# Two convolutions over eight images on one core: images written out without a barrier between them, the image buffer's row chunk outermost

## The chip, the cores and the metric

The kernel runs on one core of a Trainium2 chip. The metric is the device time of one launch in microseconds (us), the median of the runs. TensorE is called PE, its weight loads PEld, VectorE DVE, ScalarE ACT; SP is the queue that issues the DMAs.

## The reference, cut to what matters

`x` is (8, 512, 512, 16): eight images, height, width, 16 channels, in float32. Layer 0 adds to `x` a product over the height, done channel by channel after a DCT over the 16 channels; layer 1 adds a 3x3 convolution. Both start from a group norm with 8 groups of two channels over the whole image (`_gn`).

```python
def _L0_conv_ref(x, weight):
    M = dct_matrix(16)
    Ahat = jnp.einsum('Ddc,kc->Ddk', weight, M)
    Xhat = jnp.einsum('Ndnc,kc->Ndnk', x, M)
    Chat = jnp.einsum('Ddk,Ndnk->NDnk', Ahat, Xhat)
    return jnp.einsum('NDnk,kc->NDnc', Chat, M)

def _L1_conv_ref(x, filters, bias):
    out = jax.lax.conv_general_dilated(x, filters, (1, 1), 'SAME',
                                       dimension_numbers=('NHWC', 'HWIO', 'NHWC'))
    return out + bias

x = x + _L0_conv_ref(_gn(x), L0_conv_weight)
x = x + _L1_conv_ref(_gn(x), L1_conv_filters, L1_conv_bias)
```

## The kernel before, in words

One buffer, `Z` (16.8 MB of on-chip memory, one image), is used in place for all images. The 512 columns are cut into 64 groups (`NG`) of 8 columns with 16 channels, 128 values; the 512 rows into 4 chunks of 128. `Z` is declared as partition, group, 512: for a partition the four chunks of a group lie side by side, 128 float32 each (`Zx`, L127). `Zx`, `Z16` (the same bytes as float16 high and low parts) and `Zm` are views of it for the stages.

**Start.** The weight is loaded in 8 units of 8 groups (`load_natural`, L322: four DMAs of 512 KB a unit, one for a chunk; in memory a partition's piece is 4 KB in one run, in `Z` it goes to 8 groups, 512 B each). DVE reduces each unit to its largest value (L367). Then PE transposes and DCT-transforms the weight group by group (L426, L436), ACT and DVE split it in float16 parts, SP stores it as `a_split` in memory (L414) and after every 8 groups loads a unit of the first image over the used weight (L412, through L328), whose statistics DVE takes (L253). A block of its own does the forward transform of the first image.

**Forward transform** (`Forward`, L542), a group at a time: PE transposes (L560), ACT (even groups, L584) or DVE (odd, L599) subtracts the mean into the ring `xt`, PE multiplies with the scaled DCT (L569), ACT writes the high part into `Z` (L593) and DVE the low part (L608). The centred image is needed again as a residual: SP stores it pair by pair of groups to `x_transposed` (`keep`, L495, DMAs at L501). `xt` holds four pairs, so the centring of group 62 (pair 31) waits until pair 27 has landed (`wait_kept`, L531).

**An image** (`image`, L678) is one block with a program for each engine:
1. Products (L743 to L756): for channel k, 48 matmuls of 512 columns with the channel's part of the weight (`a_ring`, two slots, filled by `load_a`, L486, two DMAs of 512 KB). ACT (L849, L850) and DVE (L886, L887) copy the four banks back into `Z`. In this time SP loads the following image a second time for its statistics, in 8 units of 2 MB (`load_unit`, L305; L307) into `stage` and `xt`, with 16 KB in one run for each partition.
2. Way back (L759 to L780): four transposes a group (L765), a copy by ACT (L856), the inverse DCT on PE (L779), the residual added by DVE (L903), statistics (L897). A chain of small operations then gives scale, shift and the scaled filter taps.
3. Convolution in 34 steps (L799): ACT normalises groups (L866, L869), DVE makes the low part (L989), PE multiplies with the taps (L814, L823, L828), DVE writes the result to `out_stage` (L1007), SP stores it (L710). Beside it, where groups of `Z` are used up, SP loads the following image (L718, through L328), and from step 6 on PE runs two forward groups a step; the last ten groups (54 to 63) follow the last step. SP's order at the end: last store, wait for the last convolution product, `load_a` 0 and 1, then the pairs 27 to 31, then waits for everything it issued (L724 to L735).

`end_block` (L210) is a barrier of all engines that also sets all semaphores back to zero. It stands after each of the blocks of the start and after each image. Seven images run in a hardware loop, the eighth follows without one:

```python
        with nc.Fori(0, B - 1) as b:
            image(bass.ds(b, 1), bass.ds(b + 1, 1))
        image(slice(B - 1, B), None)
```

## Time and profile before

| | |
|---|---|
| median of 3 runs | 4061.59 us |
| the runs | 4053.65, 4061.59, 4063.03 us |
| the profiled execution | 4052.53 us, its span 4050.7 us |
| mean granted TensorE clock | 0.966 |
| PE, PEld busy | 3728.0 us (92%), 2640.3 us (65%) |
| DVE, ACT busy | 2477.3 us (61%), 1726.2 us (43%) |
| all DMA | 829.81 MB, mean 205 GB/s, 62.2% of 16 engines |

Times in rows are us from the start of the span unless marked ns. A busy PE is not PE at its peak: matmuls overlap, so the distance from one to the next says more than the time of one. The granted clock is told as a share of 2.4 GHz. "[4.12 <-DVE image L608]" behind a row says that the engine stood idle for 4.12 us before it and that this instruction ended the wait; "<-issue" means that the profile shows nothing that was waited for.

### The profile page before, as it was taken

How to read it: one execution, taken by the hardware profiler on the slowest of the kernel's cores; microseconds unless marked ns; L12 is line 12 of the kernel's file. 1: busy time of each engine (PE TensorE's matmuls, PEld its weight loads, DVE VectorE, ACT ScalarE, POOL GpSimd, SP SyncE). 2: the span in 40 equal slices, each digit the busy share in tenths (PEclk: the TensorE clock that was granted, in tenths of full speed). 3: DMA queues.
4: the chain of work that ended last, by engine and by line, in shares of the span. 5: the costliest groups of instructions: out<-in, count | busy, mean ns of one | idle time of the engine just before them, and what ended most of it. 6: DMA issues, size and time to landing. Idle time of an engine off the chain costs nothing. (4 is left out here: it accounts for less than half of the span.)

```text
span 4050.7 us, 100464 instructions
## 1 busy us (share of the span) xinstructions
PE 3728.0 (92%) x43494; PEld 2640.3 (65%) x43494; DVE 2477.3 (61%) x3895; ACT 1726.2 (43%) x2706; POOL 0.2 (0%) x4
## 2 busy tenths in 40 slices
PE   2699989899898998989898998989989899899989
PEld 1384469745795458944598446974579545894459
DVE  4763587446773487733976358744677348771296
ACT  2550257313672137611575025731367213761156
POOL 0000000000000000000000000000000000000000
PEclk9899999999999999999999999999999999999999
DMA  8976448765587546864388644876558754783334
GB/s 221 284 194 237 178 140 259 244 224 183 155 262 241 197 157 210 266 236 180 129 256 250 239 178 145 258 246 220 186 156 259 244 190 164 209 264 124 135 118 156
DMA packets 522997, 829.81 MB, mean 205 GB/s; under 512 B 31888, under 2 KB 330896, under 8 KB 498960
## 3 DMA queue, kind: packets, MB, share of 16 engines
q1 hardware_dynamic: 519952, 822.82, 62.2%
q8 instruction: 359, 5.88, 0.6%
q14 instruction: 126, 1.03, 0.1%
q10 hardware_dynamic: 2560, 0.08, 0.0%
HBM read 537.58 MB, written 285.21 MB: 203 GB/s over the span
## 5 line engine op out<-in xcount | busy, mean ns | idle before, releaser
L752 PE MATMUL banks<-image,arena 128*128 128x512 f16 x6144 | 1345.3, 382 | 46.0 <-issue 39.0
L752 PEld LDWEIGHTS banks<-image,arena 128*128 128x128 f16 x6144 | 604.6, 99 | 784.9 <-issue 72.7
L886 DVE COPY image<-banks 128x512 f32<-128x512 f32 x128 | 88.5, 692 | 927.1 <-PE banks L752 927.1
L814 PE MATMUL banks<-taps_hi,arena 128*128 128x96 f16 (+2 forms) x9216 | 603.8, 204 | 49.8 <-DVE stage L1007 26.1
L849 ACT ACTIVATE image<-banks 128x512 f32<-128x512 f32 x128 | 76.5, 598 | 1256.2 <-PE banks L752 1256.2
L569 PE MATMUL banks<-dct_scaled,transposed 128*128 128x128 f32 x4096 | 551.2, 279 | 30.5 <-DVE image L608 30.3
L814 PEld LDWEIGHTS banks<-taps_hi,arena 128*128 128x128 f16 x9216 | 533.8, 100 | 57.1 <-issue 49.8
L814 PE MATMUL banks<-taps_lo,arena 128*128 128x96 f16 (+2 forms) x4608 | 551.8, 204 | 0.0
L569 PEld LDWEIGHTS banks<-dct_scaled,transposed 128*128 128x128 f32 x4096 | 506.8, 195 | 32.3 <-issue 32.3
L989 DVE TENSOR_TENSOR arena<-image,arena 128x512 f16<-128x512 f32 x512 | 353.6, 693 | 284.4 <-ACT image L869 284.0
L779 PE MATMUL banks<-transposed,idct_scaled 128*128 128x512 f32 x1024 | 522.2, 594 | 0.0
L856 ACT ACTIVATE transposed<-banks 128x512 f32<-128x512 f32 x512 | 304.1, 597 | 350.1 <-PE banks L765 350.1
L608 DVE TENSOR_TENSOR image<-banks,image 128x512 f16<-128x512 f32 x512 | 354.0, 691 | 131.2 <-ACT image L593 130.5
L765 PEld LDWEIGHTS banks<-constants,image 128*128 128x128 f32 x2048 | 254.9, 141 | 272.4 <-issue 256.9
L866 ACT ACTIVATE arena<-image,small 128x512 f16<-128x512 f32 x512 | 412.7, 806 | 44.2 <-PE banks L828 34.9
L593 ACT ACTIVATE image<-banks 128x512 f16<-128x512 f32 x512 | 304.9, 597 | 248.8 <-PE banks L569 248.8
L869 ACT ACTIVATE image<-image,small 128x512 f32<-128x512 f32 x512 | 410.6, 802 | 0.0
L1007 DVE SCALAR_TENSOR_TENSOR stage<-banks,small 128x1024 f32<-128x1024 f32 (+2 forms) x304 | 334.8, 1110 | 70.4 <-PE banks L828 70.3
L897 DVE BATCH_NORM_STATS2 y_stats<-image 128x6 f32<-128x512 f32 x512 | 349.0, 683 | 0.0
L560 PE MATMUL banks<-constants,image 128*128 128x128 f32 x2048 | 319.7, 279 | 13.4 <-issue 7.0
L823 PE MATMUL banks<-taps_hi,arena 64*128 64x96 f16 (+2 forms) x4608 | 320.3, 200 | 5.7 <-issue 5.7
L814 PEld LDWEIGHTS banks<-taps_lo,arena 128*128 128x128 f16 x4608 | 323.1, 100 | 0.0
(105 smaller groups left out, 4309.9 us busy)
## 6 DMA issues: line engine op xcount, KB each, us to landing
image<-in_x SPq DMA_DIRECT2D x256, 512.0 KB, 6.8
arena<-a_split SPq DMA_DIRECT2D x256, 512.0 KB, 4.2
x_transposed<-transposed SPq DMA_DIRECT2D x512, 256.0 KB, 4.5
out<-stage SPq DMA_DIRECT2D x240, 512.0 KB, 4.5
arena<-x_transposed SPq DMA_DIRECT2D x72, 1024.0 KB, 4.8
stage<-in_x SPq DMA_DIRECT2D x28, 2048.0 KB, 8.2
transposed<-in_x SPq DMA_DIRECT2D x28, 2048.0 KB, 7.8
stage<-x_transposed SPq DMA_DIRECT2D x56, 1024.0 KB, 4.8
```

The costliest lines, as they stand in the source:

```text
L560: last = nc.tensor.transpose(self.t_bank(g)[:, c * P:(c + 1) * P], Zx[:, g, c, :], cst["ident"])
L569: last = nc.tensor.matmul(self.p_bank(g)[:, c * P:(c + 1) * P], f_rows(g)[:, r, h * P:(h + 1) * P], dct_r[:, :], start=True, stop=True)
L608: nc.vector.tensor_tensor(f_part(g, 1), self.p_bank(g).rearrange("p (c w) -> p c w", c=CHUNKS), f_part(g, 0), ALU.subtract).then_inc(f_lo, 1)
L752: last = nc.tensor.matmul(bank, a_ring[:, k % 2, c, w_part, o * P:(o + 1) * P], Z16[:, :, c, x_part, k, :], start=(c == 0 and w_part == 0 ...
L779: nc.tensor.matmul(ps[:, AHEAD + g % 4, :], idct_s[:, :], xt[:, g % XTS, :], start=True, stop=True).then_inc(b_product, 1)
L814: nc.tensor.matmul(banks[r][:, at * C:(at + hi - lo) * C], h_ring[:, g % HSLOTS, s, u, at_row:at_row + P], t_part[:, r, lo * C:hi * C], st ...
L823: nc.tensor.matmul(banks[0][:, at * C:(at + hi - lo) * C], h_ring[lower, g % HSLOTS, s, u, at_row - 1:at_row - 1 + P], t_part[lower, 2, lo ...
L866: nc.scalar.activation(h_ring[:, g % HSLOTS, 0, :, 1:PAIRS + 1], Z[:, g, :].rearrange("p (u i) -> p u i", u=2), ACT.Identity, bias=h_shift ...
L869: nc.scalar.activation(Z[:, g, :], Z[:, g, :], ACT.Identity, bias=h_shift, scale=h_scale).then_inc(c_norm, 1)
L897: t.done(nc.vector.bn_stats(ystat[:, g, :], Z[:, g, :]))
L989: nc.vector.tensor_tensor(h_ring[:, g % HSLOTS, 1, :, 1:PAIRS + 1], Z[:, g, :].rearrange("p (u i) -> p u i", u=2), h_ring[:, g % HSLOTS, 0 ...
L1007: last = nc.vector.scalar_tensor_tensor(out_stage[:, n % STAGES, rows.start * w * C:rows.stop * w * C] .rearrange("p (w k) -> p w k", k=C) ...
```

## The change

1. The loop is gone: the eight images are written out one after another, and there is no barrier between them. Semaphores are no longer set back; `past` keeps for each how far it was counted by the images before, and `reach` waits for that plus what the image needs. Where the barrier ordered things, waits take its place: SP waits for the stores of the last image before it loads statistics unit 0, and for the kept pairs before unit 1; PE waits for the last `c_out` and for the forward transform.
2. Product 0 of an image after the first is made in two halves of 32 groups, the second behind the last forward group. Product 15 is made in two halves as well, each with its own copies; four transposes of the way back (two before) stand ahead of the wait for the second half's copies.
3. SP at the end of an image: pairs 27 and 28, `load_a` 0, pairs 29 and 30, `load_a` 1, pair 31, with no wait for them.
4. `Z` is declared as partition, chunk, group, 128. A load then writes one run of 4 KB for each partition; what reads a whole group (L866, L869, L897, L903, L989) meets four runs of 128; the products read 8 float16 at every 512 B in place of every 2048 B.

The core of the diff; the remaining lines turn `wait_ge(s, n)` into `reach(..., s, n)`.

```diff
-        Z = sb("image", [P, NG, BANK])
-        Zx = Z[:, :, :].rearrange("p g (c w) -> p g c w", c=CHUNKS)
-        Z16 = Z[:, :, :].bitcast(FP16).rearrange("p g (c s k n) -> p g c s k n", c=CHUNKS, k=C, s=2)
-
-        Zm = Z[:, :, :].rearrange("p g (h u r k n) -> p g h u r k n", h=HALVES, u=2, r=2, k=C)
+        Z = sb("image", [P, CHUNKS, NG, P])
+        Zx = Z[:, :, :, :].rearrange("p c g w -> p g c w")
+        Z16 = Z[:, :, :, :].bitcast(FP16).rearrange("p c g (s k n) -> p c g s k n", k=C, s=2)
+
+        Zm = Z[:, :, :, :].rearrange("p (h u) g (r k n) -> p g h u r k n", h=HALVES, r=2, k=C)
+        Zh = Z[:, :, :, :].rearrange("p (u h) g i -> p g u h i", u=2)
...
+        past = {s.num: 0 for s in sems}
+
+        def reach(eng, of, n):
+
+            eng.wait_ge(of, past[of.num] + n)
...
-                eng.dma_start(Zx[:, 8 * i:8 * (i + 1), c, :], part.rearrange("p (g n) -> p g n", g=8))\
+                eng.dma_start(Z[:, c, 8 * i:8 * (i + 1), :].rearrange("p g n -> p (g n)"), part)\
                    .then_inc(arrived[i], 16)
...
+        def image_of(g):
+            return Zh[:, g, :, :, :]
...
-        def image(b, following):
+        def image(b, following, first):
...
+                    if not first:
+                        for r in range(STAGES):
+                            reach(sp, stored[r], 0)
                     if following is not None:
                         load_unit(sp, x[following], 0)
+                    if not first:
+                        for i in range(XTS // 2):
+                            reach(sp, xt_kept[i], 0)
+                    if following is not None:
                         load_unit(sp, x[following], 1)
...
                     if following is not None:
-                        sp.wait_ge(c_product, STEPS)
-                        load_a(sp, 0)
-                        load_a(sp, 1)
+                        for k in range(2):
+                            for _ in range(2):
+                                keep(sp, kept)
+                                kept += 1
+                            reach(sp, c_product, STEPS)
+                            load_a(sp, k)
                         while kept < NG // 2:
                             keep(sp, kept)
                             kept += 1
-                        all_kept(sp)
-                        for i in range(2):
-                            sp.wait_ge(a_in[i], A_LOADED * (C // 2))
...
+                        elif not first:
+                            reach(pe, a_in[k], 0)
+                        if k == 0 and not first:
+                            reach(pe, c_out, 0)
+                            reach(pe, f_lo, -(NG // 2))
+                            m_products(k, EARLY)
+                            reach(pe, f_lo, 0)
+                            m_products(k, LATE).then_inc(m_product, 1)
+                        elif k == C - 1:
+                            m_products(k, EARLY).then_inc(m_product, 1)
+                            m_products(k, LATE).then_inc(m_product, 1)
+                        else:
+                            m_products(k, WHOLE).then_inc(m_product, 1)
...
-                    pe.wait_ge(m_act, C)
-                    pe.wait_ge(m_dve, C)
-                    b_transpose(0)
-                    b_transpose(1)
+                    reach(pe, m_act, C)
+                    reach(pe, m_dve, C)
+                    for g in range(AHEAD):
+                        b_transpose(g)
+                    reach(pe, m_act, C + 1)
+                    reach(pe, m_dve, C + 1)
...
-            end_block()
-
-        with nc.Fori(0, B - 1) as b:
-            image(bass.ds(b, 1), bass.ds(b + 1, 1))
-        image(slice(B - 1, B), None)
+            image_done(following is None)
+
+        for b in range(B):
+            image(slice(b, b + 1), slice(b + 1, b + 2) if b + 1 < B else None, b == 0)
+        end_block()
```

## Rows read from the trace of the kernel before

**Rows 1.** DVE's timeline, L1007: start, length; first and last of 21 steps

```profile
606.75 1.28 DVE L1007 SCALAR_TENSOR_TENSOR stage<-banks,small 128x1024 f32<-128x1024 f32 x1
...
727.55 1.28 DVE L1007 SCALAR_TENSOR_TENSOR stage<-banks,small 128x1024 f32<-128x1024 f32 x1
```

**Rows 2.** PE's timeline at the first and at the last crossing between two images

```profile
772.17 3.31 PE L569 MATMUL banks<-dct_scaled,transposed 128*128 128x128 f32 x16 [4.12 <-DVE image L608]
781.89 18.30 PE L752 MATMUL banks<-image,arena 128*128 128x512 f16 x73 [6.41 <-issue]
...
3659.78 3.75 PE L569 MATMUL banks<-dct_scaled,transposed 128*128 128x128 f32 x16 [4.42 <-DVE image L608]
3666.27 18.91 PE L752 MATMUL banks<-image,arena 128*128 128x512 f16 x79 [2.74 <-PEq L212]
```

**Rows 3.** waits of the whole span: us in total, times, longest us

```profile
ACT transposed L584 <- DMA x_transposed<-transposed: 30.1, 7, 4.8
```

**Rows 4.** timelines of DVE and ACT ahead of the first crossing: two centrings

```profile
756.90 0.74 DVE L599 TENSOR_SCALAR transposed<-banks,small 128x512 f32<-128x512 f32 x1
...
770.13 0.69 ACT L584 ACTIVATE transposed<-banks,small 128x512 f32<-128x512 f32 x1 [4.10 <-DMA x_transposed<-transposed]
```

**Rows 5.** SP's timeline ahead of the first crossing: DMAs by line, time until issued

```profile
759.42 2.03 SPq L490 DMA_DIRECT2D arena<-a_split  x4
761.55 12.43 SPq L501 DMA_DIRECT2D x_transposed<-transposed  x10
```

**Rows 6.** one stretch: busy us of PE, PEld, DVE, ACT, POOL; PEclk, DMA, GB/s

```profile
785.00:786.00 1.00, 1.00 (x4) 0.29 (x2) 0.00 (x0) 0.00 (x0) 0.00 (x0) 0.50 0.92 393
```

**Rows 7.** PE's timeline from the last product of an image to the way back

```profile
939.67 10.52 PE L752 MATMUL banks<-image,arena 128*128 128x512 f16 x48
951.66 1.50 PE L765 MATMUL banks<-constants,image 128*128 128x128 f32 x12 [1.47 <-DVE image L887]
```

**Rows 8.** DVE's timeline at the start: first, last weight unit, last statistics

```profile
12.06 4.42 DVE L367 TENSOR_REDUCE small<-image 128x1 f32<-128x4096 f32 x1 [10.79 <-DMA image<-in_L_conv_weight]
...
64.10 4.42 DVE L367 TENSOR_REDUCE small<-image 128x1 f32<-128x4096 f32 x1 [2.33 <-DMA image<-in_L_conv_weight]
...
196.48 4.84 DVE L253 BATCH_NORM_STATS2 x_stats<-image 128x6 f32<-128x512 f32 x8 [6.87 <-DMA image<-in_x]
```

**Rows 9.** SP's timeline in the weight's transform: first and last of eight loads

```profile
89.83 4.52 SPq L328 DMA_DIRECT2D image<-in_x  x4
...
185.98 5.26 SPq L328 DMA_DIRECT2D image<-in_x  x4
```

**Rows 10.** the chain that ended last, one step of the eighth image's convolution

```profile
3945.85 2.19 PE banks L814 x54
```

**Rows 11.** DMA, packets, MB, share: windows 1-57, 759-775, 787-792, 96-185 us

```profile
q1 hardware_dynamic: 30174, 15.78, 111.7%
...
q1 hardware_dynamic: 2241, 4.67, 86.7%
...
x_transposed<-transposed SPq DMA_DIRECT2D x10, 256.0 KB, 7.1
arena<-a_split SPq DMA_DIRECT2D x4, 512.0 KB, 5.4
...
q1 hardware_dynamic: 144, 2.10, 99.5%
...
q1 hardware_dynamic: 34266, 27.33, 104.5%
```

**Rows 12.** DVE's groups by shape, 320 to 760 us: busy us, mean ns

```profile
L897 DVE BATCH_NORM_STATS2 y_stats<-image 128x6 f32<-128x512 f32 x64 | 43.6, 683 | 0.0
...
L608 DVE TENSOR_TENSOR image<-banks,image 128x512 f16<-128x512 f32 x55 | 38.0, 691 | 6.8 <-ACT image L593 6.7
L903 DVE TENSOR_TENSOR image<-banks,arena 128x512 f32<-128x512 f32 x36 | 24.7, 687 | 0.2
...
L303 DVE BATCH_NORM_STATS2 x_stats<-stage 128x6 f32<-128x512 f32 x32 | 19.3, 677 | 0.0
```

More of the change, by code:

```diff
@@ L100, with __init__ @@
 class Tally:
-    def __init__(self, sem):
-        self.sem, self.n = sem, 0
+    def __init__(self, sem, before=0):
+        self.sem, self.before, self.n = sem, before, before
     def done(self, instruction):
@@ L265, in x_means @@
             t.done(nc.vector.tensor_copy(t8a, x_mv[:, :, 0]))
-            assert t.n == X_MEANS
+            assert t.n - t.before == X_MEANS
         def x_moments(dve, t):
-            dve.wait_ge(x_pe, 1)
+            reach(dve, x_pe, 1)
             t.done(nc.vector.tensor_tensor(dev8, t8a, ps[:, SMALL, 0:8], ALU.subtract))
@@ L274, in x_moments @@
             t.done(nc.vector.tensor_tensor(t8b, sq8, x_mv[:, :, 1], ALU.add))
-            assert t.n == X_MOMENTS
+            assert t.n - t.before == X_MOMENTS
         def x_scales(dve, t):
@@ L673, in forward_groups, with image_done, add @@
             return range(min(max(F_EVERY * (n - F_AT), 0), NG), upto)
+        Y_ALL = Y_TAPS + 1
+        SLOT_BLOCKS = [len(range(q, NB, QUADS)) for q in range(QUADS)]
+        SLOT_STORES = [len(range(r, STEPS, STAGES)) for r in range(STAGES)]
+        def image_done(last):
+            def add(n, *of):
+                for one in of:
+                    past[one.num] += n
+            add(C + 1, m_product, m_act, m_dve)
+            add(NG, b_transposed, b_copied, b_product, b_sum, c_norm, c_lo)
+            add(STEPS, c_product, c_out)
+            add(Y_ALL, y_dve)
+            add(3, y_pe)
+            add(1, y_act, x_moved)
+            add(2, pads_zero)
+            for q in range(QUADS):
+                add(RESTAGED * SLOT_BLOCKS[q], restage_in[q])
+            for r in range(STAGES):
+                add(16 * SLOT_STORES[r], stored[r])
+            add(A_LOADED * (C // 2), *a_in)
+            if not last:
+                add(NG, f_transposed, f_product, f_hi, f_lo)
+                add(NG // 2, f_even, f_odd)
+                add(X_LOADED, *x_in)
+                add(16 * UNITS // 2, *stat_loaded)
+                add(X_DONE, x_dve)
+                add(2, x_pe)
+                add(1, x_act)
+                add(KEPT * (NG // XTS), *xt_kept)
         LOAD_AT = {min(n for n in range(STEPS) if split_goal(n) >= 8 * (i + 1)): i for i in range(UNITS)}
         STAT_AT = {1 + 3 * i // 2: i for i in range(UNITS)}
-        def image(b, following):
+        WHOLE, EARLY, LATE = slice(0, NG), slice(0, NG // 2), slice(NG // 2, NG)
+        def image(b, following, first):
             with nc.Block() as block:
@@ L846, in _ @@
                 def _(act):
-                    for k in range(C):
-                        act.wait_ge(m_product, k + 1)
-                        nc.scalar.activation(*m_copy(k, 0), ACT.Copy)
-                        nc.scalar.activation(*m_copy(k, 1), ACT.Copy).then_inc(m_act, 1)
+                    for k in range(C - 1):
+                        reach(act, m_product, k + 1)
+                        nc.scalar.activation(*m_copy(k, 0, WHOLE), ACT.Copy)
+                        nc.scalar.activation(*m_copy(k, 1, WHOLE), ACT.Copy).then_inc(m_act, 1)
+                    for i, part in enumerate((EARLY, LATE)):
+                        reach(act, m_product, C + i)
+                        nc.scalar.activation(*m_copy(C - 1, 0, part), ACT.Copy)
+                        nc.scalar.activation(*m_copy(C - 1, 1, part), ACT.Copy).then_inc(m_act, 1)
                     if following is not None:
-                        act.wait_ge(x_dve, GROUPS * UNITS)
+                        reach(act, x_dve, GROUPS * UNITS)
                     for g in range(NG):
@@ L888, in _ @@
                         if following is not None and k in STAT_AT:
                             x_unit_stats(dve, tx, STAT_AT[k])
+                    for i, part in enumerate((EARLY, LATE)):
+                        reach(dve, m_product, C + i)
+                        nc.vector.tensor_copy(*m_copy(C - 1, 2, part))
+                        nc.vector.tensor_copy(*m_copy(C - 1, 3, part)).then_inc(m_dve, 1)
                     if following is not None:
                         x_means(dve, tx)
-                    t = Tally(y_dve)
+                    t = Tally(y_dve, past[y_dve.num])
@@ L927, in _ @@
                     t.done(nc.vector.bn_aggr(y_mv, ystat[:, :, :].rearrange("p g s -> p (g s)")[:, 6 * Y_EARLY - 3:]))
[L928 to L929 removed]
+                    assert t.n - t.before == Y_MEAN
+                    reach(dve, y_pe, 1)
                     t.done(nc.vector.tensor_tensor(y_dev, mean_p, ps[:, SMALL, 0:1], ALU.subtract))
@@ L950, in _ @@
                     t.done(nc.vector.tensor_scalar(h_shift, y_mean, h_scale, -1.0, ALU.mult, ALU.mult))
-                    assert t.n == Y_SHIFT
+                    assert t.n - t.before == Y_SHIFT
                     t.done(nc.vector.tensor_scalar(y_sd, y_var[:, 0:1], h_scale, XSCALE, ALU.mult, ALU.mult))
@@ L972, in _ @@
                                                        ALU.mult, ALU.mult))
-                    assert t.n == Y_SCALED
+                    assert t.n - t.before == Y_SCALED
                     dve.wait_ge(t.sem, t.n)
@@ L977, in _ @@
                     t.done(nc.vector.tensor_tensor(taps_lo[:, :, :], taps_s[:, :, :], taps_hi[:, :, :], ALU.subtract))
-                    assert t.n == Y_TAPS
-                    dve.wait_ge(y_pe, 3)
+                    assert t.n - t.before == Y_TAPS
+                    reach(dve, y_pe, 3)
                     t.done(nc.vector.tensor_copy(out_shift, ps[:, SMALL, 272:272 + C]))
```

240 lines of the change are left out of this document (123 added, 117 removed).

## The prediction

> **What bounds the kernel now.** I read the granted clock and the 40 slices first, then the slowest stage of an image by its step times, then PE's timeline wherever PE stood idle between stages, then the DMA queues. An image goes through three stages, and PE sets all three: the 16 channel products (L752), the way back to pixels (L765, L779), and the convolution with the next image's forward transform beside it. In the convolution the steps follow each other every (727.55 - 606.75)/20 = 6.04 us, none of the 20 off by a hundredth [rows 1], whether a load of x is under way or not; so the busy DMA engines there cost nothing, and faster loads will buy nothing there. What can be won lies between the stages and ahead of the first image.
>
> *Between two images* [rows 2]. PE ends the products of group 61 at 772.17 - 4.12 = 768.05, stands still for 4.12 us, does the last two groups by 775.48 and stands still again for 6.41 us until the first L752 of the next image at 781.89: 13.8 us for two groups of work. The first wait goes back to ACT, whose centring of group 62 waited for a DMA, here 4.10 us until 770.13 [rows 4] and 30.1 us in the seven crossings [rows 3]: it needs slot 3 of the transposed ring, whose content (pair 27) had to be kept first. Pair 27 was centred at 756.90 + 0.74 [rows 4], but SP first waited for the last convolution product, issued four loads of a_split and came to the pairs at 761.55 [rows 5]. The second stall holds the barrier, the semaphore clearing and the jump back. The last crossing has no jump back, and there the stall is 2.74 us [rows 2]. After it the granted clock is 0.50, the lower of its two levels, still in the slice from 785 to 786 [rows 6]. At 10.52/48 = 219 ns for a product [rows 7], the 73 products in 18.30 us [rows 2] should have taken 16.0: the clock costs 2.3 us.
>
> *From the products to the way back* PE waits 1.47 us for the last copies [rows 7], 11.8 us over eight images.
>
> *Ahead of the first image* DMA is the limit: the weight's eight units are reduced 52.04/7 = 7.43 us apart [rows 8], and the loads of x in the weight's transform come (185.98 - 89.83)/7 = 13.74 us apart [rows 9]. The last unit is waited for until 196.48, 10.5 us after its issue began [rows 8].
>
> **The change, part by part.**
>
> **1. No barrier, no loop, pairs before a_split, product 0 in halves.** SP now does, after the last store, pairs 27 and 28 (four DMAs), the wait on the last convolution product, a_split 0 (two), pairs 29 and 30, a_split 1, pair 31, and only then the next image's two statistics loads, behind new waits for the stores and the pairs. Ten pair DMAs took 12.43 us to issue [rows 5], so 1.24 each; the four of a_split 2.03, so 0.5 each. From 759.4, pair 27 is issued by 761.9, pair 28 by 764.4, a_split 0 by 765.4. In the whole tail pair DMAs landed 7.1 us after their issue and a_split's 5.4 [rows 11]; pair 27 now has no a_split before it, so I give it the same 5.4: its second half is issued from 760.6 and there at 766.0, just when ACT asks for the slot (770.13 - 4.10). a_split 0, its second half issued from 764.9, is there at about 770.3. PE ends group 61 at 768.05 and needs about 2.3 us for two more groups (1.06 each and a little of the chain): 770.4. So PE and a_split meet; I charge 0.5 us. The early half of product 0, 48 matmuls of 256 columns, is 5.2 us long and covers the time in which ACT copies and DVE subtracts (0.69 us) the last group [rows 12]. a_split 1 is there by about 777, product 1 is due at 781. The statistics loads queue behind pair 31 and its landing, thus at 773 to 777 against 781.4 before: nothing is late behind them, and the load of a_split 2 behind them waits for product 0 anyway. If that cover were gone, a wait for a_split 1 would take its place, 1 us for each us of delay.
> Gain with a jump back: 13.84 - 2.3 - 0.5 = 11.0, and 2.3 for the clock: 13.3, six times: 80. Last crossing: 3666.27 - (3659.78 - 4.42) = 10.9, less 2.8, and 18.91 - 79 x 0.219 = 1.6 for the clock: 9.7. **Together 90 us.** Bounds: 60 (the first stall stays as a wait on a_split) and 98 (nothing charged).
>
> **2. Product 15 in halves, four transposes ahead.** The copies of the early half run beside the late half; the first four transposes need only the early half; the late copies end below them. The 1.47 us goes: 11.8 us. Each split product has 48 more matmuls, each with the fixed part 219 - 213 = 6 ns (512 columns at 2.4 GHz are 213): 0.28 us, 15 times, 4 us. That the weight load hides under 256 columns is shown by 54 matmuls of 96 columns in 2.19 us [rows 10], 41 ns each with a weight load each. **Net 8 us** (0 to 12).
>
> **3. The image with the chunk outermost.** (a) A load of x or of the weight has 128 pieces of 4 KB in place of 1024 of 512 B. Packets cost [rows 11]: 16 x 56 x 1.117/30174 = 33 ns for 523 B, 16 x 16 x 0.867/2241 = 99 ns for 2.08 KB, 16 x 5 x 0.995/144 = 553 ns for 14.6 KB. Between the last two a KB costs 36 ns, so 4 KB cost about 171 ns: 383 GB/s on 16 engines, where the weight came at 15.78 MB in 56 us, 282. A unit of 2.1 MB then takes 5.4 us, above DVE's 4.42 for its reduction [rows 8]: 7 x (7.43 - 5.4) = 14 us. In the transform's period the a_split stores cost what they did: 16 x 89 x 1.045 = 1488 engine-us less 24 x 1024 x 0.033, over 55 stores, is 12.2 each. A period is then 8 x 12.2 + 512 x 0.171 = 185 engine-us, 11.1 us at the same share: 7 x (13.74 - 11.1) = 18 us, and 3 at the last unit. **Together 35 us.** Bounds: 0 (see the rival) and 50.
> (b) ACT and DVE meet the image in four runs of 128. DVE's addition with four runs took 691 ns [rows 12], that with two 687; statistics over 256 runs of two 677, over one run 683. I take 0; were every such operation on the path, 4 ns x 512 are 2 us for each of them. (c) PE's products read 16 B at every 512 B where they read 16 B at every 2048 B. The trace has no such row; the excess over 213 ns could vanish (6 x 6144 = 35 us of gain) or grow to where PE is bound by its reads, which no row bounds; the cold clock's floor, 427 ns for 512 columns, is the farthest I can name. I take 0, as the piece is as long and 219 is so near the floor. (d) SP's load issues get shorter: hidden, as steps are PE's.
>
> **Sum.** 90 + 8 + 35 = 133 us against the profiled 4052.53: 3919.5. The median of the runs shown, 4061.59, stands 9 above it (two executions near 4053, two near 4062); I put the forecast in the middle of both, **3924**.
>
> **The rivals.**
> *Loads no faster.* The fast windows also differ in reading memory that lies together, while a load of x takes 4 KB from every second image row; if that sets 282 GB/s, 35 us are missing: **3959**. For it: no window of this trace has the two apart. Against: four times as much in a packet, 2.08 KB for 523 B, cost 99 ns and not 132, which a fixed part for each packet explains. Chance 0.12. The Trainium skill, "DMA: Bandwidth & Descriptors", Specifications, comes out here too: it has line rate from 512 B on, so longer pieces would gain nothing. By that the sum is 98 in place of 133; the trace agrees only if the reading order, and not the piece, explains the 282.
> *a_split takes the barrier's place.* It is issued behind four pair DMAs in a full queue, and my two times meet within half a us. If it lands 4.5 us late, 7 x 4.5 plus a cold clock again, 7 x 1.9: **3969**. Chance 0.08.
> *PE reads the image slower (ends slower than before).* L752 alone: 6144 products; from 133/6144 = 22 ns each the whole gain is eaten. At 40 ns, 246 - 133: **4170**. For it: L752 is the largest term and its step changes by four. Against: 16 B runs already stream at 219. Chance 0.05.
> *It changes little*, each stall returning as another: **4055**. Against: the stalls are PE's own and the work that would fill them is not shorter. Chance 0.02.
>
> **How the numbers follow.** Forecast 0.73. Low end: 4052.5 less (98 + 12 + 50), 3892, and a few us for a product nearer its floor: 3888. High end: the two rivals above the forecast, 3969, and the higher runs' offset: 3972. Faster than by 0.3% (12 us, about what a measurement of this kernel can tell): 0.73 + 0.12 + 0.08 = 0.93; same 0.02; slower 0.05.
>
> **What would show it.** Right: PE idle between the last forward product and L752 under 2 us and the clock at 1.00 there; no wait of ACT for a DMA before group 62; L765 after L752 without idle; weight reductions 5 to 6 us apart; loads at 11 us in the transform; steps still at 6.04 us; L752 at 219 ns. Wrong: reductions still 7.4 us apart (loads); L752 waiting for arena<-a_split (second rival); product times over 225 ns (third).

## The result, and the profile after

The changed kernel takes 3957.47 us (median of 4 runs, 3953.83 to 3965.28) against 4062.14 us for the kernel before beside it (4 runs): ratio 0.9749, 95% interval 0.973 to 0.9769. By medians 104.7 us are gone. The profiled executions lie 87.2 us apart (spans 4050.7 and 3963.5), because the one shown ahead was among the quicker runs of its kernel and the one after is the longest of its own. All stage times below come from these two spans, so they add up to 87.2.

| mean over the seven images that have a successor, us | before | after |
|---|---|---|
| start of the span to the first product of image 0 | 300.45 | 275.30 |
| 16 products | 168.33 | 167.15 |
| last product to the way back | 1.47 | -0.16 (they overlap) |
| way back and the chain of small operations | 94.58 | 94.33 |
| convolution: first tap matmul to the start of the last DVE step | 192.92 | 196.59 |
| from there to the end of the last forward product | 17.66 | 12.46 |
| from there to the next image's first product | 5.87 | 2.02 |

An image is 8.5 us shorter, seven times 59; the start gives 25.2 and the eighth image 2.9. One row has the other sign: the convolution became 3.7 us longer, 26 us over seven images.

The head of the page, the line of the load queue, and PE's waits (line waited for, us in total, times, longest). Before, the load queue showed 519952 packets for the same 822.82 MB:

```profile
span 3963.5 us, 100745 instructions
...
PE 3713.5 (94%) x44214; PEld 2704.6 (68%) x44214; DVE 2480.3 (63%) x3911; ACT 1726.3 (44%) x2722; POOL 0.2 (0%) x4
...
q1 hardware_dynamic: 261904, 822.82, 60.2%
```

```profile
PE banks L891 <- issue: 14.3, 19, 2.1
PE banks L808 <- PEq L726: 14.1, 7, 2.7
...
PE banks L905 <- issue: 12.6, 15, 2.8
PE banks L900 <- issue: 8.7, 12, 2.2
```

"issue" is idle time for which the profile shows nothing that was waited for. L891, L900 and L905 are the tap matmuls (before: L814, L823, L828). They hold 35.6 us of it in 46 stalls. The kernel before had 15.2 us of it in its convolution stage, forward transposes (L560) included:

```profile
PE banks L560 <- issue: 7.0, 7, 1.1
...
PE banks L823 <- issue: 5.7, 8, 1.3
...
PE banks L828 <- issue: 2.5, 5, 0.8
```

The first crossing to the next image, in the timelines of PE and then of SP. They answer to [rows 2, 5]:

```profile
744.50 1.13 PE L582 MATMUL banks<-dct_scaled,transposed 128*128 128x128 f32 x8 [0.17 <-DVE image L621]
745.83 1.13 PE L582 MATMUL banks<-dct_scaled,transposed 128*128 128x128 f32 x8 [0.20 <-DVE image L621]
749.68 5.54 PE L808 MATMUL banks<-image,arena 128*128 128x256 f16 x34 [2.73 <-PEq L726]
```

```profile
735.58 3.89 SPq L508 DMA_DIRECT2D x_transposed<-transposed  x4
739.52 1.74 SPq L497 DMA_DIRECT2D arena<-a_split  x2
741.38 3.92 SPq L508 DMA_DIRECT2D x_transposed<-transposed  x4
745.34 1.52 SPq L497 DMA_DIRECT2D arena<-a_split  x2
746.97 1.88 SPq L508 DMA_DIRECT2D x_transposed<-transposed  x2
749.61 0.34 SPq L314 DMA_DIRECT2D stage<-in_x  x1
```

The wait for pair 27 is gone: forward groups now follow each other without the 4.12 us of [rows 2], and ACT has no wait for x_transposed left. But 2.73 us remain between the last forward product (its end is 746.96) and the first half product, and what ends them is an instruction of PE's own sequencer, L726, the opening line of the image's block. SP's next program begins at 749.61, within a tenth of a microsecond of PE's. The engines leave the block together. At the last crossing, the one that had no jump back before, 1.83 us are left where [rows 2] had 2.74:

```profile
3581.93 0.27 PE L808 MATMUL banks<-image,arena 128*128 128x256 f16 x1 [1.83 <-PEq L726]
```

The granted clock after it (us, busy us of PE, PEld, DVE, ACT, POOL, then PEclk, DMA share and GB/s):

```profile
750.00:751.00 1.00, 1.00 (x12) 0.89 (x10) 0.00 (x0) 0.00 (x0) 0.00 (x0) 1.00 0.99 358
751.00:752.00 1.00, 1.00 (x7) 0.71 (x5) 0.00 (x0) 0.00 (x0) 0.00 (x0) 0.51 0.99 389
...
754.00:755.00 1.00, 1.00 (x9) 0.82 (x8) 0.00 (x0) 0.00 (x0) 0.00 (x0) 0.78 0.99 426
755.00:756.00 1.00, 1.00 (x12) 0.90 (x10) 0.00 (x0) 0.00 (x0) 0.00 (x0) 1.00 1.03 442
```

The lower level (0.50, that is 1.2 GHz) still comes, for some 3.3 us. It comes after three of the seven crossings: the 16 products of the next image then take 167.7 to 167.8 us, and 166.16 after the four others.

From the products to the way back, PE's timeline; L840 begins before the last product's row has ended, where [rows 7] had 1.47 us:

```profile
441.83 1.80 PE L808 MATMUL banks<-image,arena 128*128 128x256 f16 x15
443.47 1.91 PE L840 MATMUL banks<-constants,image 128*128 128x128 f32 x16
```

At the start, the first and the last weight unit in DVE's timeline [rows 8], and the first and the last load of x in SP's [rows 9]:

```profile
11.43 4.42 DVE L374 TENSOR_REDUCE small<-image 128x1 f32<-128x4096 f32 x1 [10.17 <-DMA image<-in_L_conv_weight]
...
48.33 4.42 DVE L374 TENSOR_REDUCE small<-image 128x1 f32<-128x4096 f32 x1 [0.44 <-DMA image<-in_L_conv_weight]
```

```profile
74.32 2.07 SPq L335 DMA_DIRECT2D image<-in_x  x4
...
163.35 2.12 SPq L335 DMA_DIRECT2D image<-in_x  x4
```

Units come (48.33 - 11.43)/7 = 5.27 us apart, before 7.43. Periods of the weight's transform are (163.35 - 74.32)/7 = 12.72 us, before 13.74. The four DMAs of a load are issued in 2.1 us where they took 4.5 to 5.3 [rows 9].

Last, the convolution. The first load beside the image in SP's timeline, and DVE's steps across it, which answer to [rows 1]:

```profile
559.97 2.93 SPq L335 DMA_DIRECT2D image<-in_x  x4
```

```profile
570.55 1.28 DVE L1089 SCALAR_TENSOR_TENSOR stage<-banks,small 128x1024 f32<-128x1024 f32 x1 [1.66 <-PE banks L905]
...
640.66 1.28 DVE L1089 SCALAR_TENSOR_TENSOR stage<-banks,small 128x1024 f32<-128x1024 f32 x1
646.70 1.28 DVE L1089 SCALAR_TENSOR_TENSOR stage<-banks,small 128x1024 f32<-128x1024 f32 x1
653.43 1.28 DVE L1089 SCALAR_TENSOR_TENSOR stage<-banks,small 128x1024 f32<-128x1024 f32 x1
```

Most steps still last 6.04 us (640.66 to 646.70), but here and there one is longer (6.73 to 653.43), and PE's timeline has a stall without a visible cause in each of these, 1.89 us in the step that DVE waited for at 570.55:

```profile
569.30 0.21 PE L900 MATMUL banks<-taps_lo,arena 64*128 64x96 f16 x1 [1.89 <-issue]
...
1045.68 0.21 PE L905 MATMUL banks<-taps_lo,arena 64*128 64x96 f16 x1 [2.81 <-issue]
```

A stall can cost more than its length: behind the one that ended at 569.30 the granted clock falls too; behind the longer one it stays at 1.00.

```profile
571.00:572.00 1.00, 1.00 (x7) 1.00 (x5) 0.84 (x1) 0.34 (x1) 0.00 (x0) 0.50 0.28 98
```

What marks these places is a count. Stretches from one stall to the next, with the columns of the windows above: PE's matmuls plus its weight loads make 510 and 513.

```profile
1503.90:1513.94 10.04, 8.06 (x255) 7.68 (x255) 7.71 (x17) 7.56 (x12) 0.00 (x0) 1.00 0.72 253
1975.50:1986.22 10.72, 8.65 (x257) 8.28 (x256) 8.20 (x19) 7.77 (x12) 0.00 (x0) 1.00 0.88 317
```

With PE's waits for semaphores counted as well, all 35 stalls of 0.3 us and more lie whole multiples of 256 instructions apart, to within two instructions. In the kernel before, the stalls come in pairs 256 apart. So in these traces PE stalls only at fixed places of its program, 256 instructions apart, and only at some of them. The Trainium skill, "Runtime: NRT & Kernel Launch", section Instruction fetch mechanics, says that an engine's code is refilled by its sequencer through a DMA queue in 16 KiB blocks of 256 instructions, and calls the crossing "mostly hidden". The spacing agrees; q8, the instruction queue in the profile, moved 5.77 MB in 352 packets, 16.4 KB each, and 352 blocks of 256 are what PE's 90215 instructions fill. "Hidden" does not hold here: single crossings cost up to 2.81 us.

The trace times these packets, and so shows what ends the stalls. Take the longest. SP issued a load of x from 1034.68 on (first row). PE passed the fixed place 256 instructions ahead of the stall at 1038.89. From 1038.90 to 1043.30 q8 moved nothing. Its one packet in the window from 1043 to 1044 (second row) began at 1043.40 and took 0.95 us, 5.9% of that microsecond on 16 engines. PE went on at 1045.68:

```profile
1034.68 2.13 SPq L335 DMA_DIRECT2D image<-in_x  x4
```

```profile
q8 instruction: 1, 0.02, 5.9%
```

All 46 stalls end so, 1.09 to 1.56 us after a packet of q8 has landed. The packet starts late; it does not take longer. For the 35 longer stalls it began 2.0 to 5.4 us after PE had passed the place 256 instructions ahead, in the median 4.0, and took 0.95 us. In 33 of the 35 a load of x was on its way in that time.

### The profile page after: what moved, and what is told of

The parts are those of the page before. It is cut to its first block and busy times, and to the rows that moved or that the text cites. A ratio compares the mean times of both kernels' runs of the same rounds, so it can differ in the third digit from the quotient of the medians.

```text
span 3963.5 us, 100745 instructions
## 1 busy us (share of the span) xinstructions
PE 3713.5 (94%) x44214; PEld 2704.6 (68%) x44214; DVE 2480.3 (63%) x3911; ACT 1726.3 (44%) x2722; POOL 0.2 (0%) x4
## 3 DMA queue, kind: packets, MB, share of 16 engines
q1 hardware_dynamic: 261904, 822.82, 60.2%
q8 instruction: 352, 5.77, 0.6%
## 5 line engine op out<-in xcount | busy, mean ns | idle before, releaser
L808 PE MATMUL banks<-image,arena 128*128 128x512 f16 (+1 forms) x6864 | 1336.2, 358 | 18.3 <-PEq L726 14.1
L808 PEld LDWEIGHTS banks<-image,arena 128*128 128x128 f16 x6864 | 673.9, 98 | 679.9 <-issue 22.6
L891 PE MATMUL banks<-taps_hi,arena 128*128 128x96 f16 (+2 forms) x9216 | 608.3, 205 | 56.8 <-DVE stage L1089 23.6
L891 PEld LDWEIGHTS banks<-taps_hi,arena 128*128 128x128 f16 x9216 | 535.2, 100 | 66.0 <-issue 58.7
L891 PE MATMUL banks<-taps_lo,arena 128*128 128x96 f16 (+2 forms) x4608 | 553.3, 205 | 4.8 <-issue 4.8
L582 PE MATMUL banks<-dct_scaled,transposed 128*128 128x128 f32 x4096 | 542.8, 276 | 2.6 <-DVE image L621 2.6
L582 PEld LDWEIGHTS banks<-dct_scaled,transposed 128*128 128x128 f32 x4096 | 498.6, 192 | 4.9 <-issue 4.9
L840 PEld LDWEIGHTS banks<-constants,image 128*128 128x128 f32 x2048 | 254.8, 141 | 252.7 <-issue 250.7
L621 DVE TENSOR_TENSOR image<-banks,image 128x512 f16<-128x512 f32 x512 | 354.2, 692 | 105.5 <-ACT image L606 104.7
L891 PEld LDWEIGHTS banks<-taps_lo,arena 128*128 128x128 f16 x4608 | 323.4, 100 | 5.0 <-issue 4.8
L905 PE MATMUL banks<-taps_hi,arena 64*128 64x96 f16 (+2 forms) x4608 | 321.5, 200 | 5.0 <-issue 5.0
L900 PE MATMUL banks<-taps_hi,arena 64*128 64x96 f16 (+2 forms) x4608 | 321.3, 200 | 5.1 <-issue 5.1
```

The costliest lines, as they stand in the source:

```text
L582: last = nc.tensor.matmul(self.p_bank(g)[:, c * P:(c + 1) * P], f_rows(g)[:, r, h * P:(h + 1) * P], dct_r[:, :], start=True, stop=True)
L621: nc.vector.tensor_tensor(f_part(g, 1), self.p_bank(g).rearrange("p (c w) -> p c w", c=CHUNKS), f_part(g, 0), ALU.subtract).then_inc(f_lo, 1)
L808: last = nc.tensor.matmul(bank, a_ring[:, k % 2, c, w_part, o * P:(o + 1) * P], Z16[:, part, c, x_part, k, :], start=(c == 0 and w_part == ...
L891: nc.tensor.matmul(banks[r][:, at * C:(at + hi - lo) * C], h_ring[:, g % HSLOTS, s, u, at_row:at_row + P], t_part[:, r, lo * C:hi * C], st ...
L900: nc.tensor.matmul(banks[0][:, at * C:(at + hi - lo) * C], h_ring[lower, g % HSLOTS, s, u, at_row - 1:at_row - 1 + P], t_part[lower, 2, lo ...
L905: last = nc.tensor.matmul(banks[1][:, at * C:(at + hi - lo) * C], h_ring[upper, g % HSLOTS, s, u, at_row + 1:at_row + 1 + P], t_part[upper ...
```

## The experiments

Three questions were open. **Theory 1**: what is left of the stall between images is a meeting of all engines at the close of each image's block, and so the early half of product 0 covers nothing; rival: it is a late transfer or late work. **Theory 2**: the loads in 4 KB pieces hold up PE's next code and so lengthen the convolution; rivals: the number of loads, or written-out code, does it. **Theory 3**: the order of SP's issues, not the missing barrier, ended the wait for pair 27.

All runs in one table. "Stalls" is the sum of the "issue" waits of PE in the convolution stage of all eight images, forward products included; "tail and gap" are the last two rows of the first table. The expectations count stalls of 0.3 us and more only, by which the changed kernel has 33.5. The columns from "start" on come from one profiled execution of each kernel.

| kernel | median us | ratio, 95% interval | start | convolution | stalls | tail and gap |
|---|---|---|---|---|---|---|
| before | 4062.14 | 1 | 300.5 | 192.9 | 15.2 | 23.5 |
| after | 3957.47 | 0.9749 (0.973 to 0.9769) | 275.3 | 196.6 | 35.6 | 14.5 |
| one_block | 3940.33 | 0.9709 (0.9688 to 0.9731) | 274.2 | 195.8 | 30.9 | 12.5 |
| product0_whole | 3958.44 | 0.9752 (0.9736 to 0.9768) | 272.6 | 195.5 | 27.5 | 14.6 |
| one_eighth_loads | 3918.21 | 0.9649 (0.9633 to 0.9665) | 276.5 | 190.2 | 0.7 | 14.4 |
| unrolled_old_layout | 3968.73 | 0.978 (0.9759 to 0.9801) | 298.9 | 193.9 | 18.8 | 14.5 |
| loop_new_layout | 4052.27 | 0.9986 (0.9976 to 0.9997) | 275.2 | 196.8 | 32.3 | 23.5 |
| pieces512 | 3961.74 | 0.9759 (0.9736 to 0.9782) | 299.2 | 192.8 | 16.3 | 14.4 |
| pieces2k | 3953.45 | 0.9735 (0.9719 to 0.9752) | 278.2 | 194.5 | 27.0 | 14.5 |
| spaced4k | 3954.16 | 0.9745 (0.9727 to 0.9763) | 275.2 | 193.9 | 20.6 | 15.3 |
| old_sp_order | 3998.36 | 0.9846 (0.983 to 0.9862) | 273.4 | 196.6 | 35.3 | 19.5 |
| ob_images512 | 3915.19 | 0.9646 (0.963 to 0.9663) | 273.5 | 191.8 | 10.1 | 12.4 |

**One block for all images (one_block).** Every engine's program holds all eight images; the waits stay. What the block's close had ordered beside them needs one wait: statistics unit 1 goes into a buffer that the last forward products read.

```diff
-            with nc.Block() as block:
+            programs = {}
...
+        with nc.Block() as block:
+            def written_out(name):
+                def program(eng):
+                    for b in range(B):
+                        images[b][name](eng)
+                        image_done(b + 1 == B)
...
                             reach(sp, xt_kept[i], 0)
+                        reach(sp, f_product, 0)
```

> The changed kernel with all eight images in one block, so that no block closes between images; SP waits for the last forward product before statistics unit 1. Theory 1 (the close of an image's block still makes all engines meet, and that is what PE's 1.8 to 2.7 us ahead of product 0 is): PE goes from the last forward product to product 0 within 0.5 us, the clock stays at 1.00, crossings are 2 us shorter and the products up to 2 us: 3930 to 3940 us. Rival (PE waits there for a_split 0): the 1.8 us stay, now as a wait for arena<-a_split, and the time stays at 3957. Second rival (the first half finds the engines busy elsewhere): PE starts early but ACT and DVE are late with the copies, 3950.

Measured: 17 us less than the changed kernel, at the upper end of what theory 1 said. PE's timeline and the clock at the first crossing of this kernel (L816 is its product line):

```profile
744.82 1.13 PE L582 MATMUL banks<-dct_scaled,transposed 128*128 128x128 f32 x8 [0.20 <-DVE image L621]
745.79 12.59 PE L816 MATMUL banks<-image,arena 128*128 128x256 f16 x105
```

```profile
745.00:746.00 1.00, 1.00 (x10) 0.99 (x10) 0.69 (x1) 0.27 (x2) 0.00 (x0) 1.00 1.06 408
746.00:747.00 1.00, 1.00 (x12) 0.89 (x10) 0.38 (x1) 0.59 (x1) 0.00 (x0) 1.00 1.06 389
747.00:748.00 1.00, 1.00 (x12) 0.90 (x10) 0.37 (x2) 0.00 (x0) 0.00 (x0) 1.00 1.14 389
```

The half product starts before the last forward product's row ends, DVE and ACT write the last group beside it, and the clock stays at 1.00. The clock holds at all seven crossings: the 16 products behind each take 166.16 to 166.18 us. Only now does the early half cover what it was meant to cover. Its waits show the a_split rival as well, with what it really costs, 1.4 us in two crossings:

```profile
PE banks L816 <- DMA arena<-a_split: 1.4, 2, 1.1
```

**Product 0 in one piece (product0_whole).** The same question from the other side.

```diff
-                            reach(pe, f_lo, -(NG // 2))
-                            m_products(k, EARLY)
                             reach(pe, f_lo, 0)
-                            m_products(k, LATE).then_inc(m_product, 1)
+                            m_products(k, WHOLE).then_inc(m_product, 1)
```

> The changed kernel, with product 0 of every image made in one piece, behind the wait for the last forward group. Theory 1 (each image's block still closes with a meeting of all engines, so the early half has nothing left to cover): the gap to the next image's first product stays at 1.8 to 2.1 us, and the median at 3957, within 5 us either way. Rival (the early half covers the writing of the last group, as was predicted): the gap grows by 1 to 2.5 us, seven times, and the median to 3965 to 3975.

Measured: 3958.44, within 1 us of the changed kernel, with a gap of 2.16 us where that has 2.02. While the block closes between two images, halving product 0 is worth nothing. Theory 1 stands.

**The layout undone, the rest kept (unrolled_old_layout), and the layout alone in the kernel before (loop_new_layout).** The declaration of `Z`, its views and what reads whole groups are set as in the other kernel, as in the diff ahead.

```diff
-        Z = sb("image", [P, CHUNKS, NG, P])
...
-        Z16 = Z[:, :, :, :].bitcast(FP16).rearrange("p c g (s k n) -> p g c s k n", k=C, s=2)
...
+        Z = sb("image", [P, NG, BANK])
```

(In the kernel, the view `Z16` of the new layout ends in p g c s k n, as here; the diff ahead of the prediction has p c g.)

> The changed kernel with the image buffer as before (partition, group, 512), so that loads write 512 B pieces. Theory 2 (the PE stalls without a visible cause in the convolution, some 33 us in all, come with the loads in 4 KB pieces): the convolution stage of an image goes from 196.6 back to 193 us, the stalls fall to some 11 us, and the start costs 25 us more: about 3955 to 3960 us. Rival (the stalls come with the code being written out): stage at 196.6, start 25 us more, 3982 us.

> The kernel before, with its loop and barriers, and only the image buffer's layout changed. Theory 2 (stalls come with 4 KB pieces): start 25 us shorter, convolution stage 196.6 in place of 193 in seven images, crossings as before or 1 us shorter: 4055 to 4062 us. Rival (stalls come with the written-out code): start 25 us shorter and nothing else: 4037 us.

Measured: taking the layout back costs 11.3 us; putting it alone into the kernel before gains 0.14% (4052.27 against 4058.53 beside it). Both show the same two halves: the start is 24 to 25 us shorter with the new layout, and the convolution 2.7 to 3.9 us longer, seven times. The stalls go with the layout (32.3 in the loop, 18.8 without it in written-out code). That the code is written out is not the cause. Neither median is in its range: 3968.73 for 3955 to 3960, where the stalls fell to 17.8 us by the expectations' count and not to 11, and 4052.27 for 4055 to 4062.

**Loads in pieces of 512 B and of 2 KB in the new layout (pieces512, pieces2k).** The first splits each DMA of a load in two that take every other group, so no piece is longer than 512 B while the two together still read the same memory; the second cuts it into two halves of four groups.

```diff
+                for odd in range(2):
+                    to = Z[:, c, 8 * i:8 * (i + 1), :].rearrange("p (a two b) n -> p two a (b n)", two=2, b=1)
+                    of = part.rearrange("p (a two w) -> p two a w", two=2, w=1 * P)
+                    eng.dma_start(to[:, odd, :, :], of[:, odd, :, :]).then_inc(arrived[i], 16)
```

> The changed kernel with its layout, but each load of a chunk as two DMAs of every other 512 B piece, so that only the size of the pieces is as before (and the number of DMAs double). Theory 2: stalls fall to some 11 us, convolution stage 193, start as before: 3955 to 3960. Rival (layout as the engines meet it, or written-out code): stage stays at 196.6, 3982. If the start alone moves by 25 us, that shows that the start's gain is the piece size and not the order in which memory is read.

> The changed kernel with each load of a chunk as two DMAs of 2 KB pieces. Theory 2a (amount queued at once): start almost as with 4 KB (weight units 5.5 to 5.7 us apart), stalls as with 4 KB since as much is queued nearly as fast: 3957 to 3962. Theory 2b (size of the piece): stalls in between, some 20 us, stage 194.5: 3945 to 3952.

The weight's first and last reduction in DVE's timeline of pieces512:

```profile
12.02 4.42 DVE L376 TENSOR_REDUCE small<-image 128x1 f32<-128x4096 f32 x1 [10.76 <-DMA image<-in_L_conv_weight]
...
63.49 4.42 DVE L376 TENSOR_REDUCE small<-image 128x1 f32<-128x4096 f32 x1 [2.59 <-DMA image<-in_L_conv_weight]
```

(63.49 - 12.02)/7 = 7.35 us: with the layout kept, the old speed is back. So the start's gain is the length of the piece; the number of DMAs is not it, as 2 KB pieces, with as many, keep most of it (278.2). The convolution answers the other way: 192.8, 194.5 and 196.6 us for 512 B, 2 KB, 4 KB. The stalls are 16.3, 27.0 and 35.6 us, but kernels that load alike differ among themselves: the five with 4 KB in one burst have 27.5 to 35.6, the four with 512 B beside the images 10.1 to 18.8. By its stalls, then, 512 B is told from 4 KB, and 2 KB is not. Both medians are a little above what the piece's size was expected to give (3961.74 for 3955 to 3960, 3953.45 for 3945 to 3952). Over all, the three are within 9 us of each other: what the start gains the convolution gives back.

**The same 4 KB pieces, not in one burst (spaced4k).** One DMA of a load beside each of four stores in place of four together.

```diff
                                 reach(sp, c_lo, 8 * (LOAD_AT[n] + 1))
-                                load_natural(sp, x[following], LOAD_AT[n], x_in)
                             store(n, w0, w1)
+                            for at, i in LOAD_AT.items():
+                                if following is not None and at <= n < at + CHUNKS:
+                                    load_natural(sp, x[following], i, x_in, (n - at,))
```

> The changed kernel with 4 KB pieces, but the four DMAs of a load one a step, each behind the step's store, in place of four at once. Theory 2a (a fetch of PE's code waits behind the amount that is queued at once, 2 MB issued in 2.1 us): stalls fall to some 12 us, convolution stage 193, 3930 to 3937 us. Theory 2b (a fetch waits behind the single large piece on each DMA engine, however few are queued): stalls stay near 33 us, stage 196, 3957.

Measured: stalls of 20.6 us, where the kernels with the burst have 27.5 to 35.6, and a convolution 2.7 us shorter, at the same piece and the same number of bytes. Some of it comes back in the tail, 13.47 for 12.46 us, as the last loads come later, and the median moves by 3 us only, less than the runs of a kernel differ. It lies between the two forecasts. So how much is queued at a time counts beside the piece; neither alone explains the 35.6.

**An eighth of the bytes (one_eighth_loads).** The same 32 DMAs at the same places, each with one of its eight groups; the other seven keep what stood there, so this kernel's output is another.

```diff
-                eng.dma_start(Z[:, c, 8 * i:8 * (i + 1), :].rearrange("p g n -> p (g n)"), part)\
+                eng.dma_start(Z[:, c, 8 * i:8 * i + n, :].rearrange("p g n -> p (g n)"), part[:, 0:n * P])\
...
-                                load_natural(sp, x[following], LOAD_AT[n], x_in)
+                                load_natural(sp, x[following], LOAD_AT[n], x_in, 1)
```

> The changed kernel, with each in-loop load of x into the image buffer cut to the first of its eight groups (one piece of 512 B for a partition in place of one of 4 KB, the same 32 DMAs at the same places; the other seven groups of a unit keep what stood there, so images 2 to 8 are computed from other numbers). Theory 2 (PE's next code comes late because it stands behind the loads' data): PE's stalls without a visible cause in the convolution fall from 33.5 us over seven images to 5 to 12, the first convolution product to the last step from 196.6 us to 192 to 193, the median from 3957 to 3925 to 3935. Rival (the stalls come from PE's program itself or from the number of loads issued, not from their bytes): stalls stay at 25 us or more, the stage at 195.5 or more, the median at 3950 to 3962.

PE's waits of this kernel: all that is left of "issue" in the span,

```profile
PE banks L905 <- issue: 0.4, 2, 0.2
PE banks L900 <- issue: 0.3, 1, 0.3
```

and DVE's steps over the same stretch, 6.04 us each:

```profile
577.87 1.28 DVE L1089 SCALAR_TENSOR_TENSOR stage<-banks,small 128x1024 f32<-128x1024 f32 x1
...
698.67 1.28 DVE L1089 SCALAR_TENSOR_TENSOR stage<-banks,small 128x1024 f32<-128x1024 f32 x1
```

(698.67 - 577.87)/20 = 6.04. The stalls vanish, the convolution is 190.2 us, and the median falls by 39. It is below what was expected (3925 to 3935), because the kernel before, too, loses time to its loads here: its convolution is 2.7 us longer than this one. The loads' bytes cause the stalls; shown. And what they hold up is PE's code: for the 35 blocks that came late in the changed kernel, the packet of q8 begins here 1.5 us (median, at most 2.1) after PE has passed the place 256 instructions ahead, where it was 4.0 there; the 0.95 us that it takes are the same. Whether it waits behind the loads in a DMA engine, at the memory or at a port is not shown.

**SP's old order at the end of an image (old_sp_order).**

```diff
-                        for k in range(2):
-                            for _ in range(2):
-                                keep(sp, kept)
-                                kept += 1
-                            reach(sp, c_product, STEPS)
-                            load_a(sp, k)
+                        reach(sp, c_product, STEPS)
+                        load_a(sp, 0)
+                        load_a(sp, 1)
```

> The changed kernel with SP's order at the end of an image as before: wait for the last convolution product, a_split 0 and 1, then pairs 27 to 31. Theory 3 (half of the crossing's gain is that pair 27 no longer waits behind a_split): ACT waits some 4 us for a DMA before group 62 again and PE's clock falls, a crossing is 4 to 5 us longer: 3985 to 3992 us. Rival (with the barrier's clearing and the jump gone the pairs land in time anyway): 3957.

Measured: 41 us slower than the changed kernel, more than the 28 to 35 expected. The wait is back in PE's list with the size that ACT's had in [rows 3]:

```profile
PE banks L582 <- DVE image L621: 29.6, 7, 5.0
```

The tail is 17.61 us again. Theory 3 stands: of the change's gain this is the largest single part. Whether it gives as much with the barrier in place was not run.

**What both causes suggest (ob_images512).** One block for all images, 4 KB pieces for the weight and the first image, where DMA sets the pace, and 512 B pieces beside the images, where PE does.

```diff
+                if not fine:
+                    eng.dma_start(Z[:, c, 8 * i:8 * (i + 1), :].rearrange("p g n -> p (g n)"), part)\
+                       .then_inc(arrived[i], 16)
+                    continue
+                for odd in range(2):
...
-                                load_natural(sp, x[following], LOAD_AT[n], x_in)
+                                load_natural(sp, x[following], LOAD_AT[n], x_in, True)
```

> All eight images in one block, loads in 4 KB pieces for the weight and the first image, in 512 B pieces (two DMAs of every other piece) for the following images. If the gain of the start and the loss in the convolution are both due to the size of the pieces, and the crossing's gain is independent of it: start as with 4 KB (first product at 274 to 276 us), convolution stage 193 us in place of 196 in seven images, crossings as in one block: 3940 - 7 x 3 = 3915 to 3922 us, faster than both kernels. Rival (the stalls come from the written-out code's own fetches and fell by chance in the other run): 3940.

Measured: 3915.19 us (3910.94 to 3919.85), ratio 0.9646 (0.963 to 0.9663), 42 us below the changed kernel. It beats both kernels, as was expected.

## Why the prediction came out as it did

The sign and the range were right, and the forecast of 3924 was 33 us too low. The range held in part by luck: its high end came from the a_split rival, which did not come, and not from the loss that did, which had no term. That 3957 lies beside the 3959 of loads that are no faster is chance as well, since the loads are faster. Of the signs of being right, the steps at 6.04 us and the loads at 11 us failed, the clock at 1.00 at three of seven crossings, and the idle time under 2 us at two. By the spans, 133 us were summed up and 87 came. The shortfall lies in three terms:

- **Part 1, the crossing.** Pairs ahead of a_split did what was said: the wait for pair 27 is gone, a_split lands as PE needs it, and the tail is 5.2 us shorter. What failed is "the early half of product 0 covers the time in which ACT copies and DVE subtracts the last group". The change removes the barrier and the loop but keeps one block for each image, and each close is a meeting of all engines (one_block, product0_whole). So PE still stands still for 1.8 to 2.7 us, and in some images the clock falls again, where no stall and no cold clock were counted. What went from the second stall is mostly the jump back: without it the gap was 2.74 us already, and is 1.83. With it, the six stalls of 6.0 to 6.7 us all ended 1.39 to 1.58 us after a packet of PE's code had landed. Parts 1 and 2 together came to 88 us with the eighth image's share, for 98 forecast: 7 x (5.20 + 3.85 + 1.18 + 1.63 + 0.25) = 84.8, and 2.9.
- **Part 2, product 15.** Right: the 1.47 us went, seven times and once more, and the price of the added matmuls is too small to be told from the clock's.
- **Part 3, the start.** The weight was right, 5.27 us a unit for 5.4. The periods of the weight's transform were the mis-sized term: 12.72 us, not 11.1, so 7 us and not 18 over seven of them. There, loads alternate with stores of 256 KB; DMA's share in this stretch (80 to 163 us) is 97.9%, not the 104.5% that was carried over, and with stores at the 12.2 engine-us assumed, (16 x 12.72 x 0.979 - 97.6)/512 gives some 198 ns for a packet of 4 KB, where 171 were interpolated; the mean of the packets' own records there is 201 ns. The start gave 25 us for 35.

```profile
q1 hardware_dynamic: 11442, 27.49, 97.9%
```

- **The convolution.** The step that failed most is in the first paragraph: "the busy DMA engines there cost nothing, and faster loads will buy nothing there". They bought less than nothing: 3.7 us an image, 26 us, of which 20 stand in the lists as stalls (35.6 against 15.2). What the sum left out is that PE's code comes through DMA as well, and late where loads are queued. [rows 1] were 20 even steps of one image, read as a rule. The same trace's list of waits held the 15.2 us of "issue" stalls in this stage, which the prediction did not use.

The rival by which loads would not become faster is false (pieces512). Beside it, the Trainium skill's "DMA: Bandwidth & Descriptors", section Specifications, has line rate from 512 B on; units at 7.35 us in 512 B pieces and 5.27 us in 4 KB pieces do not agree with it. The a_split rival was right in that the two meet, and wrong in the price. PE's reads at the new step cost nothing: a product stage, the columns of 768 whole matmuls, takes 166.16 us where the clock stayed up, 216 ns for each, for 219 forecast.

## What to carry to other kernels

Between two stages, look first at which DMA the last piece of work waits for and what its queue issues before it: putting the pairs' stores ahead of the a_split loads was worth some 40 us here. Removing a barrier gains its full price only if nothing else on the same boundary, such as the close of a block, still makes the engines meet. Take long pieces where DMA sets the pace, and where an engine with a long program sets it, in a loop or written out, move the same bytes in short pieces or spread out. Before calling transfers hidden, count that engine's stalls without a visible cause, and see whether they end behind a packet of the instruction queue.

## What was not expected of the hardware

- Bulk loads cost PE time although it reads none of their data for a while: 35.6 us of stalls at 4 KB, 27.0 at 2 KB, 16.3 at 512 B, 20.6 at 4 KB spread out, 0.7 with an eighth of the bytes. Each stall ends 1.1 to 1.6 us after a late block of 256 of PE's instructions has landed.
- A packet of 4 KB was dearer between stores than in loads alone: 201 ns in the mean from 80 to 163 us, 167 from 1 to 46. The medians are alike (159 and 160 ns), so some packets took much longer and most did not.
- The granted clock fell to 0.50 after stands of PE of 2.73, 1.83 and 1.91 us between images, and stayed at 1.00 after 1.92, 1.83, 2.09 and 1.83 us. What decides it stays open.
- Whether the length of the piece or the amount queued weighs more in the stalls stays open too; 512 B pieces spread out were not tried.
